# An attention and expert block: the opening work of GpSimd is put in another order, with unused matmuls in two waits

### What is the reference?

```python
def _attn_core(q, k, v, extra_bias=None, causal_bool=False, tril_diag2_additive=False):
    w = einsum('bhqd,bhkd->bhqk', q, k) / sqrt(HD)          # 16 heads of 8
    if causal_bool: w = where(tril, w, finfo.min)
    if tril_diag2_additive: w = w + where(tril(k=2) == 0, finfo.min, 0)
    if extra_bias is not None: w = w + extra_bias
    return einsum('bhqk,bhkd->bhqd', softmax(w), v)

x = layer_norm(LN(x0), ln1);   q, k, v = split(x @ c_attn_w + c_attn_b)
h = _attn_core(q, k, v, causal) @ attn_proj_w + attn_proj_b + LN(x0)
q = layer_norm(h, lnx) @ q_attn_w + q_attn_b;   k, v = split(enc @ x_kv_w + x_kv_b)
h = h + _attn_core(q, k, v, scorer_logits, tril_diag2) @ x_proj_w + x_proj_b
h = h + gelu(layer_norm(h, ln2) @ fc_w + fc_b) @ mlp_proj_w + mlp_proj_b
x = x0 + LN(h)
out = x + LN(shared_expert(x) + top-2 of 8 experts(x))
```

### Which lines change?

On GpSimd, the clear of the second pair's `q_op`, and the slot fill of its `k_op`, go behind the first pair's key DMAs, and behind a wait for the first score (`s_ps`). The first two rounds of maxima go ahead of work that came before them, and the residual norms, the encoder's parts, two bias additions, two slot fills, the router's shapes and two splits into three parts go later; four of them land at the end of the iteration g = 1. On ScalarE, the two calls of `norm_y` go into the exponentials of g = 0 and g = 1. On VectorE, one `ones` goes ahead of two `zeros`. The sync queue sends its rounds of maxima earlier. On TensorE, 8 and 6 matmuls are added whose results nobody reads.

```diff
--- before.py
+++ after.py
@@ -304,7 +304,7 @@
 
         LEAD, START = 19, 17
 
-        WARM_START = 13
+        WARM_START, WARM_SCORES, WARM_KEYS = 13, 8, 6
         LAST = ATTENTIONS - 1
         A, B2ND = 0, 1
         assert PAIRS == 2 and UT == 2
@@ -538,10 +538,10 @@
             self_part(sq.mid, A, q_op, q_parts, 1, Q_SLOTS, sq_dma)
             self_part(sq.lo, A, q_op, q_parts, 2, Q_SLOTS, sq_dma)
 
+            max_rows(0)
             sp.wait_ge(filled.sem, K1_FILLED)
             self_part(sq.hi, B2ND, q_op, q_parts, 0, Q_SLOTS, sq_dma)
             self_part(sk.hi, B2ND, k_op, k_parts, 0, K_SLOTS, sk_dma)
-            max_rows(0)
             load_experts(0)
             max_rows(1)
             self_part(sq.mid, B2ND, q_op, q_parts, 1, Q_SLOTS, sq_dma)
@@ -550,12 +550,13 @@
             self_part(sk.lo, B2ND, k_op, k_parts, 2, K_SLOTS, sk_dma)
             max_rows(2)
             load_experts(1)
+            max_rows(3)
             sp.wait_ge(filled.sem, XK_FILLED)
             for n in range(3):
                 sp.wait_ge(kx_split.sem, n + 1)
                 slots(xk_op, kx_parts[:, n], K_SLOTS[n], xk_dma)
-            max_rows(3)
             load_experts(2)
+            max_rows(4)
             sp.wait_ge(bias_split.sem, 4)
             for n in range(3):
                 for side in range(2):
@@ -564,7 +565,6 @@
                                  bias_parts[:, n:n + 1, :].to_broadcast([1, HEADS, XT])).then_inc(xk_dma.sem, 16)
             load([(wmlp_all[:], w_mlp)], loaded_wide)
             sp.wait_ge(filled.sem, XQ_FILLED)
-            max_rows(4)
             for g in range(2, UNITS + 2):
                 max_rows(2 * g + 1)
                 cross_part(xq.hi, g - 2, 0)
@@ -727,35 +727,32 @@
             other_shapes()
             input_rstd(B2ND)
             first_keys(sk.hi, 0)
+            first_keys(sk.mid, 1)
+            first_keys(sk.lo, 2)
+
+            pool.wait_ge(*s_ps.part(0, 1))
             fill(q_op[:, B2ND].bitcast(F32), 0.0)
             assert FILLED[0] == Q1_FILLED
-            first_keys(sk.mid, 1)
-            first_keys(sk.lo, 2)
             fill_slot(flat(k_op[:, B2ND]), 0)
             assert FILLED[0] == K1_FILLED
+            maxima_parts(pool, 0)
+            rest_part(pool, sq, qf, qr, q_parts[:, B2ND], B2ND, 0, NT)
+            rest_part(pool, sk, kf, kr, k_parts[:, B2ND], B2ND, 0, NT)
+            maxima_parts(pool, 1)
+            low_part(pool, sq, qr, q_parts[:, B2ND], B2ND, 0, NT)
+            low_part(pool, sk, kr, k_parts[:, B2ND], B2ND, 0, NT)
+            maxima_parts(pool, 2)
             residual_rstd(A)
             residual_rstd(B2ND)
-            rest_part(pool, sq, qf, qr, q_parts[:, B2ND], B2ND, 0, NT)
-            rest_part(pool, sk, kf, kr, k_parts[:, B2ND], B2ND, 0, NT)
-            maxima_parts(pool, 0)
             fill_slot(flat(xk_op), 0)
             assert FILLED[0] == XK_FILLED
             encoder_parts()
-            maxima_parts(pool, 1)
-            low_part(pool, sq, qr, q_parts[:, B2ND], B2ND, 0, NT)
-            low_part(pool, sk, kr, k_parts[:, B2ND], B2ND, 0, NT)
+            maxima_parts(pool, 3)
+            pool.wait_ge(loaded_out.sem, OUT)
+            add_bias(y_all[:, pair_tiles(A)], bo, y_ready.done(A), yb_ready)
             pool.wait_ge(loaded_next.sem, NEXT)
             three_parts(pool, bias_parts, key_bias, key_res, bias_split)
-            maxima_parts(pool, 2)
             fill_slot(flat(xq_op[:, A]), 1)
-            fill_slot(flat(xq_op[:, B2ND]), 1)
-            assert FILLED[0] == XQ_FILLED
-            router_shapes()
-            pool.wait_ge(loaded_out.sem, OUT)
-            add_bias(y_all[:, pair_tiles(A)], bo, y_ready.done(A), yb_ready)
-            maxima_parts(pool, 3)
-            add_bias(y_all[:, pair_tiles(B2ND)], bo, y_ready.done(B2ND), yb_ready)
-            three_parts(pool, b2_parts, b2, b2_res, b2_split)
             for g in range(1, LAST):
                 if 2 <= g < UNITS + 2:
                     cross_input(g - 2)
@@ -765,11 +762,18 @@
                 if 2 <= g < UNITS + 2:
                     low_part(pool, xq, xqr, xq_parts, g - 2, place(g)[2], T)
                 maxima_parts(pool, max_round(g + 1, 0))
+                if g == 1:
+                    fill_slot(flat(xq_op[:, B2ND]), 1)
+                    assert FILLED[0] == XQ_FILLED
                 if 2 <= g < UNITS + 2:
                     add_bias(h1[:, tiles(g - 2)], bxo, n_cross.out.done(g - 2), h1b_ready)
                 elif g >= UNITS + 2:
                     add_bias(h2[:, tiles(g - UNITS - 2)], bmlp, n_mlp.out.done(g - UNITS - 2), h2b_ready)
                 maxima_parts(pool, max_round(g + 1, 1))
+                if g == 1:
+                    add_bias(y_all[:, pair_tiles(B2ND)], bo, y_ready.done(B2ND), yb_ready)
+                    router_shapes()
+                    three_parts(pool, b2_parts, b2, b2_res, b2_split)
 
             mlp_input(1)
             add_bias(h2[:, tiles(1)], bmlp, n_mlp.out.done(1), h2b_ready)
@@ -985,18 +989,18 @@
             values(A)
             queries_and_keys(B2ND)
             clear_values(B2ND)
-            norm_y(A)
+
+            maxima_out(0)
             values(B2ND)
-            norm_y(B2ND)
-
-            maxima_out(0)
             middle_part(sq, qr, q_parts, B2ND)
             middle_part(sk, kr, k_parts, B2ND)
             exps(0, 0, 1)
             maxima_out(1)
             exps(0, 1, 4)
             maxima_out(2)
-            exps(0, 4, 8)
+            exps(0, 4, 6)
+            norm_y(A)
+            exps(0, 6, 8)
             for g in range(1, LAST):
                 maxima_out(2 * g + 1)
                 exps(g, 0, 1)
@@ -1008,6 +1012,8 @@
                 exps(g, 1, 2)
                 if 2 <= g < UNITS + 2:
                     cross_queries(g - 2)
+                if g == 1:
+                    norm_y(B2ND)
                 exps(g, 2, 4)
                 context_out(g - 1)
                 exps(g, 4, 5)
@@ -1413,9 +1419,9 @@
                 dve.tensor_scalar(tiny[:, 0, j], mvx[:, j, :, 1], EPS, None, ALU.add).then_inc(var_y.sem, 1)
             input_tiles(B2ND)
             first_parts()
+            ones(v_st[:, 0], v_cleared.done(A))
             zeros(xv_st[:])
             zeros(max_parts[:])
-            ones(v_st[:, 0], v_cleared.done(A))
             ones(xv_st[:], (zeroed.sem, ZERO_XV))
             encoder_values()
             maxima(0, HEADS)
@@ -1876,14 +1882,13 @@
                     up(j, n)
                     down(j, n - 2)
 
-            def keep_warm(count, weights, moving):
-
+            def keep_warm(count, out_):
 
                 for _ in range(count):
-                    pe.matmul(ps[:, 0, 0:moving.shape[-1]], weights, moving, start=True, stop=True)
+                    pe.matmul(out_, identf[:], identf[:], start=True, stop=True)
 
             pe.wait_ge(shaped.sem, IDENTITY)
-            keep_warm(WARM_START, identf[:], identf[:])
+            keep_warm(WARM_START, ps[:, 0, 0:128])
             input_T(A)
             pe.wait_ge(loaded_first.sem, FIRST)
             pe.wait_ge(*w_ordered.done(0))
@@ -1893,6 +1898,7 @@
             input_T(B2ND)
             encoder()
             projections(B2ND)
+            keep_warm(WARM_SCORES, ps[:, 0, 0:128])
             pe.wait_ge(shaped.sem, IDENTITY_B)
             pe.wait_ge(masks_in.sem, 16)
             for n in range(0, 6, 2):
@@ -1905,6 +1911,8 @@
             max_rows(0)
             two_queries(START - 3)
             query_scores(START - 1)
+            pe.wait_ge(*mT_sb.done(0))
+            keep_warm(WARM_KEYS, way_late(0)[:, 0:128])
             pe.wait_ge(*v_sb.done(B2ND))
 
             steps(0, 0, 2)
```

### What did one profiled run look like?

The page is one execution under the profiler, slowest core; times in us unless marked ns, Lnnn a source line. Parts: engine busy times, 40 slices in busy tenths (PEclk is TensorE's granted clock), DMA queues, the critical chain, the costliest instruction groups (busy, mean ns, idle before and its releaser), DMA issues.

```text
span 215.9 us, 5565 instructions; the slowest of 8 cores (212.8 to 215.9 us)
## 1 busy us (share of the span) xinstructions
PE 185.8 (86%) x2078; PEld 121.4 (56%) x2078; DVE 159.1 (74%) x508; ACT 123.9 (57%) x201; POOL 86.5 (40%) x189
## 2 busy tenths in 40 slices
PE   5793738798999998998999888989999999999960
PEld 5551525445655665655665554756556857566850
DVE  5779596558787868888688751395991899799883
ACT  2264964247667586775867678676568132825211
POOL 5758968665145334453244241145030222003012
PEclk9979696569999999999999999999999999999995
DMA  3646415372501103011030000000000000000101
GB/s 95 164 109 191 128 31 160 108 189 38 173 27 44 38 12 79 12 49 33 9 81 6 12 9 6 0 5 0 0 3 0 0 0 2 3 0 2 49 2 49
DMA packets 12723, 10.34 MB, mean 48 GB/s; under 512 B 1886, under 2 KB 11992, under 8 KB 12696
## 3 DMA queue, kind: packets, MB, share of 16 engines
q1 hardware_dynamic: 12408, 9.20, 16.0%
q0 software_dynamic: 288, 0.79, 1.3%
HBM read 3.71 MB, written 0.52 MB: 20 GB/s over the span
## 4 chain that ended last, share of the span: by engine, by line
PE 53%; DVE 25%; ACT 5%; issue 5%; POOL 4%; DMA 3%; SPq 3%; DVEq 0%; POOLq 0%; ACTq 0%
PE ps L1519 13%; PE ps L1716 9%; PE ps L1653 8%; DVE rowmax L1155 7%; PE ps L1848 6%; PE ps L1797 3%; PE ps L1664 3%; SPq L502 3%; PE ps L1510 3%; DMA xq_op<-q_parts 2%; PE ps L1659 2%; POOL tiny L644 2%; DVE k_parts L420 1%; PE ps L1515 1%; PE ps L1612 1%
## 5 line engine op out<-in xcount | busy, mean ns | idle before, releaser
L1155 DVE TENSOR_REDUCE rowmax<-ps 128x3 f32<-128x384 f32 (+1 forms) x128 | 67.5, 556 | 24.8 <-PE ps L1612 23.5
L864 ACT ACTIVATE probs<-ps 128x768 f32<-128x768 f32 (+1 forms) x64 | 51.9, 812 | 31.9 <-PE ps L1664 31.4
L1612 PE MATMUL ps<-identb,masks 64*128 64x128 bf16 x256 | 34.4, 228 | 0.0
L1664 PE MATMUL ps<-identb,masks 64*128 64x128 bf16 x256 | 34.0, 224 | 0.0
L952 ACT ACTIVATE silu_a<-ps,w_ffn 128x512 f32<-128x512 f32 x17 | 11.6, 683 | 21.1 <-PE ps L1519 21.1
L1653 PE MATMUL ps<-q_op,k_op 64*128 64x256 bf16 x64 | 19.1, 298 | 5.2 <-DMA q_op<-maxT 2.3
L1848 PEld LDWEIGHTS ps<-w_ffn,hT 128*128 128x128 f32 x144 | 19.1, 191 | 7.1 <-issue 5.3
L1598 PE MATMUL ps<-k_op,q_op 64*128 64x256 bf16 x64 | 17.1, 309 | 5.1 <-DMA k_op<-k_parts 3.5
L1848 PE MATMUL ps<-w_ffn,hT 128*128 128x128 f32 x144 | 20.0, 279 | 0.1
L1664 PEld LDWEIGHTS ps<-identb,masks 64*128 64x128 bf16 x256 | 19.1, 99 | 1.3
L1612 PEld LDWEIGHTS ps<-identb,masks 64*128 64x128 bf16 x256 | 19.5, 101 | 0.6
(11 more groups left out here) (212 smaller groups left out, 443.9 us busy)
## 6 DMA issues: line engine op xcount, KB each, us to landing
w_ffn<-w_experts SPq DMA_DIRECT2D x3, 579.0 KB, 4.9
q_op<-q_parts SPq DMA_DIRECT2D x12, 128.0 KB, 2.4
xq_op<-q_parts SPq DMA_DIRECT2D x24, 64.0 KB, 2.1
k_op<-k_parts POOLq DMA_DIRECT2D x6, 128.0 KB, 3.0
k_op<-k_parts SPq DMA_DIRECT2D x6, 128.0 KB, 3.3
wmlp_all<-w_mlp SPq DMA_DIRECT2D x1, 516.0 KB, 3.8
x_all<-x SPq DMA_DIRECT2D x2, 256.0 KB, 3.5
xk_op<-silu_a SPq DMA_DIRECT2D x6, 64.5 KB
```

The costliest lines, as they stand in the source:

```text
L864: act.activation(probs[:, four % 2, 2 * (n % 2):2 * (n % 2) + 2, 0:width], ps[:, 2 * (n % 2):2 * (n % 2) + 2, 0:width], ACT.Exp).then_inc( ...
L1155: dve.tensor_reduce(rowmax[:, g % 2, :, column_of(h)], scores, AX.X, ALU.max).then_inc(s_max.sem, 1)
L1612: last = pe.matmul(blocks, mask_q[own_rows(h), s], unit_columns(h), start=False, stop=s == 1, skip_group_check=True)
L1664: last = pe.matmul(blocks, mask_k[own_rows(h), s], unit_columns(h), start=False, stop=s == 1, skip_group_check=True)
```

### What were the times without the change?

| what | value |
|---|---|
| time, two runs | 230.9 us and 219.23 us |
| time of the profiled execution | 217.77 us |
| its span, slowest core (4) | 215.9 us |
| spans of the eight cores | 212.8 to 215.9 us |
| mean granted TensorE clock, core 4 / the others | 0.942 / 0.949 to 0.958 |
| TensorE (PE) busy | 185.8 us (86%) |
| VectorE (DVE) busy | 159.1 us (74%) |
| ScalarE (ACT) busy | 123.9 us (57%) |
| GpSimd (POOL) busy | 86.5 us (40%) |
| chain of waits: PE / DVE / ACT / POOL / DMA | 53% / 25% / 5% / 4% / 3% |

### What was predicted before the run?

The prediction took the opening to be bound by the arrival of the first pair's keys. Its sum was 217.8 - 2.6 (opening) - 1.5 (clock) + 0.8 (`norm_y`) + 2.2 (GpSimd jobs) = 216.7 us, between 212.5 and 220.5.

### Faster or slower?

The kernel now needs 1.5% more time.

The kernel became slower: ratio 1.0147 to the kernel before, 95% interval 1.0092 to 1.0202. The medians of all runs are 221.77 us (11 runs) and 219.04 us (10 runs); runs in which one die had a lower clock are in these medians but not in the ratio. The profiled execution took 220.45 us against 217.77, and its slowest core, 4, spans 218.6 us against 215.9. The other cores are longer too: 215.1 to 218.6 us against 212.8 to 215.9. Yet the mean granted clock of most of them is higher, 0.957 to 0.978 against 0.942 to 0.958.

The account below looks back on a forecast made before the run.

Parts of the forecast that it names:

- GpSimd's clear had stretched VectorE's cast: Opening: beside GpSimd's clear the cast took 2.85 us; with the clear moved, first score at about 20.5 us instead of 22.87.
- The opening gains 2.6 us: Before the first score and maxima: about 2.3 us from the shorter cast, 0.4 us from `norm_y` out of the way.
- the clock 1.5 us: Core 4, half clock from 35 to 45 us after a wait for the maxima's DMA: filling that wait gains 1.5 us.
- The unused matmuls keep the clock up: Added TensorE matmuls fill the waits before the first score and for the maxima's DMA; the clock gain was put at 1.5 us.
- `norm_y` among the exponentials costs 0.8 us: ScalarE: `norm_y`, now between exponentials, delays two of them, a cost of about 0.8 us.
- The three jobs make TensorE stand almost 3 us: Ahead of the first cross attention's input: slack 0.5 us, delay 3.4 us, perhaps 0.7 us made up, cost 2.2 us.
- strongest way to the other side: The new stand brings TensorE to half clock for ten microseconds, costing 3 us more, about 220 us; no separate chance given.

### Why was the prediction wrong?

The prediction gave 216.7 us, between 212.5 and 220.5, a slight gain on 217.8. Measured was a loss, ratio 1.0147. **The main cause is the place of three GpSimd jobs (a bias addition, the router's shapes, the split of b2), 3.4 us of work, ahead of the first cross attention's input: moved there alone in the kernel before, they made it slower by a ratio of 1.0219, and taken out of there in the changed kernel, they gave 1.8 points back, to 0.997.** The prediction had this cost in its sum at 2.2 us, and it measured 4.2. A second step failed with it: a wait for a DMA in the opening, worth about 2.5 us, that the prediction put at nothing. Point by point:

1. *GpSimd's clear had stretched VectorE's cast; moved, it brings the first score to about 20.5 us.* Right. On core 4 the cast of the keys took 0.43 us instead of 2.85, and the first score came at 20.79 us instead of 22.87. On the other seven cores it was the cast of the queries that had been stretched, to 2.40 or 2.41 us, and their first scores came 0.7 to 1.9 us earlier. No run moved the clear alone. The Trainium skill, "SBUF — State Buffer", section "Who interferes with whom", says that a cast which uses both of VectorE's port pairs and a GpSimd instruction exclude each other on the shared pair for a whole instruction; the trace agrees in that the cast ended only 0.28 us behind the clear (18.24 and 17.96 us on core 4), though the 2.42 us that it lost are more than the clear's 1.82.

2. *The opening gains 2.6 us, the clock 1.5 us.* Right up to 34 us and then not: on core 4 the third round's maxima were whole 4.84 us earlier, but the first attention output came only 2.20 us earlier. In between lies a wait that the prediction did not have. It moved the maxima forward in time without asking what stood ahead of their DMA in the sync queue. Before, the second pair's six hi transfers had gone out ahead of the first maxima, and the expert weights were issued at 31.64 us, 3.2 us ahead of the second round. Now transfers and weights follow each other from 27.95 to 32.38 us, and the second round's maxima right behind them needed 7.2 us to land; TensorE stood up to 3.64 us. With the first 579 KB of weights moved behind the third round alone, the stand was gone on all cores and the ratio was 1.0033 instead of 1.0147, about 2.5 us. The Trainium skill, "DMA: Bandwidth & Descriptors", section "Queues, rings and completion order", says that a DMA engine consumes the descriptors of a ring in order; the landing times, up to 7.2 us behind the weights and at most 3.9 us without them, agree with that.

3. *The unused matmuls keep the clock up.* Right for the clock (1.00 instead of 0.61 from 20 to 35 us on core 4), not for the time: with them left out, the ratio was 1.0153 instead of 1.0147. On core 4 the clock from 40 to 45 us stayed at 0.50 with them: the stand ahead of it was now at another DMA than the one they fill. That half clock was also less general than one core suggested: before, only cores 0 and 4 had it from 40 to 45 us and the other six had 1.00; after, four cores had 0.50 to 0.78 there.

4. *`norm_y` among the exponentials costs 0.8 us.* Too much. From the fourth round's maxima to the first attention output, the stretch that now holds both calls, the cores took 12.11 us before and 11.92 after (medians). With both waits mended it was 12.37, so the calls cost some 0.3 us at most there.

5. *The three jobs make TensorE stand almost 3 us, of which 0.7 us is made up, so 2.2 us.* **This is the main term that failed.** The mechanism was right, a stand of 2.77 to 2.80 us on every core of each kernel that has these jobs late, but the size was not, as nothing of it was made up: TensorE came out of the stand at a lower clock (0.66 from 65 to 70 us on core 4; the next projections took 1.22 us instead of 0.70), and the step from the first to the second attention output grew by 4.2 us, from 13.25 to 17.49 (medians). The prediction had named the half clock behind the stand as its strongest way to the other side, with 220 us, but left it out of its sum.

These two sizes are about the whole distance: 2.0 us too little for the stand and 2.5 us for the wait that was missed make 4.5 us, and from a forecast gain of 1.1 us to the measured loss of about 3.2 us (0.0147 times 218) it is 4.3. With the jobs early and the weights behind the third round, both at once, the ratio was 0.9844, a gain of about 3.4 us. The opening's terms in the prediction (2.6 and 1.5, less 0.8 for `norm_y`) come to 3.3, but that does not show each of them: `norm_y` was put too high, and the gain from the clock was not measured by itself.

### What carries over to other kernels?

"Move it later, that engine is idle there" is a claim on the slot, not on the engine: look for the work that follows the slot in the engine's queue and how much slack its reader has. Here GpSimd was idle 3.3 us ahead of one round of maxima, the jobs fitted there, and one round later, with 0.5 us of slack, they cost about 4 us. When a stretch is made earlier, read the DMA queue at its new times as well: a small transfer that everything waits for belongs ahead of a bulk load that nobody needs yet. And a stand of TensorE is priced with the clock behind it, not by its length alone.

### What did the runs show of the hardware?

Behind the stand of 2.78 us, in a TensorE that had run at full clock from 50 us on, the granted clock fell on every core of the four kernels that have the stand: the lowest 5 us window between 60 and 70 us shows 0.50 to 0.82. In the three kernels without it every core shows 1.00 from 60 to 70 us. Its cost on the step was 1.5 times its length (4.2 us for 2.78).

Of VectorE's cast and GpSimd's clear in the kernel before, by the recorded starts, the cast came first: 15.39 us against 16.14 on core 4, and 14.27 against 14.58 on core 1, where the cast of the queries took 2.41 us. It still ended after the clear. When these casts began, GpSimd had key DMAs on record as being issued (until 16.15 and 14.59 us), but casts beside such an issue in the kernel after took 0.43 to 0.48 us, so it was the clear that stretched them. The rule of the Trainium skill ("SBUF — State Buffer", section "Who interferes with whom") that the one issued first gets the pair would make the cast the winner by these starts; the measurement says that it lost. GpSimd's recorded starts are rough, so which of the two was issued first is not shown. VectorE's row maxima, in contrast, were untouched: eight of them took 3.81 us beside the clear and the slot fill in the kernel after, six took 2.88 us in the kernel before, where neither ran beside them, 0.48 us each in both. The same section of the Trainium skill says that such reductions never contend on this chip, and the trace agrees.
